# The turn of the first stage in 13 runs of matmuls in place of 17, with the borders between the stages rewritten

## The chip, the cores and the metric

The kernel runs on the 8 cores of one Trainium2 chip. The time is that of the slowest core, in device microseconds (us). In the stages that this case speaks of every core does the same work on the whole sequence; only the softmax attention and what follows it are divided among the cores. Engines are called as in the profile: PE is TensorE (PEld its weight loads), DVE is VectorE, ACT is ScalarE, POOL is GpSimd and SP is the queue that issues the DMAs.

## The reference, cut to what matters

The sequence has 4096 tokens with 256 features. Four layers are added to x one after the other, each on the layer norm of x:

```python
# stage 1: attention with a Taylor feature map, 16 heads, in chunks of 128 tokens
def step(carry, xs):
    S, z = carry
    qi, ki, vi = xs                                   # features 1, x, x*x of queries and keys
    attn = einsum('bhid,bhjd->bhij', qi, ki) * mask
    num = einsum('bhij,bhje->bhie', attn, vi) + einsum('bhid,bhde->bhie', qi, S)
    den = attn.sum(-1) + einsum('bhid,bhd->bhi', qi, z)
    yi = num / (den[..., None] + EPS)
    S = S + einsum('bhjd,bhje->bhde', ki, vi); z = z + ki.sum(2)
    return ((S, z), yi)
x = x + y @ Wo.T
# stage 2: FFN, every input and weight rounded to FP4 in blocks of 16 (fp4_quant_dequant)
x = x + fp4_linear(silu(fp4_linear(n, w_gate)) * fp4_linear(n, w_up), w_down)     # 256 -> 704 -> 256
# stage 3: a state space layer with a scan over the sequence
# stage 4: keys, queries, values; softmax attention, 16 heads; a top-2 mixture of 8 experts
```

## The kernel before

**Stage 1** (`taylor_attention`) works on 32 tiles of 128 tokens. The work on a tile is cut into kinds of steps, and the table `TURN` says in which order PE does them in one turn i, each with the tile i + lag that it works on. In words: `xT` turns the normed x, `qk` and `v` project it to queries, keys and values, `bq` and `bk` turn queries and keys, `a` makes the queries' products, `sc` the scores (two halves), `out` the sum of weights times values and of queries times the state (two halves, 0 and 1), `jn` the new part of the state (three parts), `yT` turns the result and `p` is the output projection. DVE walks a list `STEPS` of its own in the same turns; ACT follows `ORDER`, the list that PE works through. Every engine does its list strictly in order, and semaphores alone tie them together. PE's steps differ in how the array is cut: rows read `128*128`, `128*64`, `64*128`, `64*64` or `128*32`. A run is a stretch of neighbouring steps of one such kind.

The waits that matter below: both halves of `out` write the same PSUM tile `ob`. DVE's `scale` reads it, divides, and counts up `y_done`. `out` of half 1 begins with

```python
                    if 2 * n + half > 0:
                        pe.wait_ge(y_done, 2 * n + half)
```

so it can't begin before DVE's `scale` of half 0 of the same tile is done. DVE's `add_state` part 2 waits for PE's `jn` part 2. The steps `sum_keys`, `products`, `sum_products` and `take_opposite` (the keys' steps) make the keys' features of the next tile, and `project` (`p`) waits for `rest_of_y` of its tile. Results that leave PE for ACT or DVE go through a ring of three PSUM banks: the step that takes a bank waits until the one three places before it in the ring has been read.

In turns 4 to 21 DVE also quantizes one piece of the FFN's weights, `scale_piece` ahead of `scale` of half 0 and `round_piece` behind `norm`. A step of products of fp32 matrices in the kernel is three matmuls, of a high part and a rest (`multiply`, L103 to L105; `multiply_by_columns`, L112, is one).

**Stage 2** (`ffn`) works on the same tiles with a pipeline of quantizing (DVE, ACT, POOL), turning (`turn`, L1333), `gate_up` and `down`. At its start the 18 quantized weight pieces are loaded from DRAM and turned by PE (L1006). **Stages 3 and 4** (`state_space`, `project_keys_values`) begin like stage 2 with the layer norm's statistics over all 32 tiles, which DVE and ACT sum up (L171 to L192), and each stage is a block of its own with a barrier at its end.

Of the kernel before, what the change touches and what calls it, by code (L numbers as in the profile page):

```python
# [13 lines left out]
P = 128  # L14
# [33 lines left out]
CG = 32  # L48

# [146 lines left out]

def taylor_attention(nc, g, a, quantized):
# [23 lines left out]
    COLUMNS = 64  # L221
    KA = 3
# [10 lines left out]
    with Scope(nc, "tay") as st:  # L233
# [10 lines left out]
        ka = [st.sb(f"ka{i}", [P, H, P]) for i in range(2)]  # L244
# [23 lines left out]
        NCONST = 2 * DEEP + 2 + 2 + 2  # L268

# [88 lines left out]
        other_variances, other_roots, other_inverses = layer_stats(g, st, SECOND, NT)  # L358
        transfers, scale_piece, round_piece, normalize_and_finish = quantize_weights(a, st, quantized)
        with nc.Block() as block:  # L360

            @block.sync
            def _(sp):
                load(sp, 0, FIRST)
                load_weights(sp)
                load(sp, FIRST, 2 * SECOND)
                load_output_weight(sp)
                load(sp, 2 * SECOND, NT)
                transfers(sp)

            @block.gpsimd
            def _(pool):
                make_constants(pool)
                rest_of_weight(pool, 3, o_rest)
                rest_of_weight(pool, 4, o_rest)
                normalize_and_finish(pool)

            @block.vector
            def _(dve):
# [109 lines left out]
                def add(n):  # L489
# [4 lines left out]
                    dve.bn_stats(g.six[:, n, :], x)  # L494

                STEPS = [(sum_keys, 1, ()), (products, 1, ()), (sum_products, 1, ()), (rest_of_x, 3, ()),
                         (take_opposite, 1, ()), (scale, 0, (0,)), (add, -1, ()),
                         (keep_causal, 1, (0,)), (add_state, 0, (0,)), (norm, 4, ()), (scale, 0, (1,)),
                         (rest_of_keys, 2, ()), (add_state, 0, (1,)), (keep_causal, 1, (1,)), (rest_of_queries, 2, ()),
                         (add_state, 0, (2,)), (last_products, 3, ()), (rest_of_y, 0, (0,)),  # L500
# [35 lines left out]
            def _(act):  # L536
# [100 lines left out]
            def _(pe):  # L637
# [2200 lines left out]
```

## Time and profile before

| | |
|---|---|
| median of 3 runs (lowest to highest) | 1705.64 us (1693.72 to 1707.01) |
| the profiled execution | 1688.51 us |
| its span on the slowest core, core 0 | 1686.8 us |
| spans of the other cores | 1677.3 to 1681.4 us |
| mean granted TensorE clock | 0.967 to 0.974 of full speed |
| PE busy over the span | 1582.7 us (94%) |
| DVE busy over the span | 1325.8 us (79%) |
| ACT busy over the span | 971.0 us (58%) |
| POOL busy over the span | 392.6 us (23%) |

In the trace stage 1 lies between 0 and 700 us, stage 2 up to 959, stage 3 up to 1182, keys and values up to 1254, the softmax attention up to 1632 and the rest up to the end.

A busy share is an average over stages with different limits. What a change in one stage is worth is read in that stage, from rows with a start and an end.

### The profile page before, as it was taken

The numbers are of one execution on the slowest core, as the hardware profiler recorded it, in microseconds if no ns is written. First come the engines' busy times: TensorE is split into PE (matmuls) and PEld (weight loads), VectorE is DVE, ScalarE is ACT, GpSimd is POOL, SyncE is SP. The second block draws the span as 40 slices with busy tenths as digits, with TensorE's granted clock in tenths as the row PEclk, the third lists the DMA queues.
The fourth block names the chain that finished last, engine by engine and source line by source line (L and its number), as shares of the span: only waits on it lengthen the run. The fifth ranks groups of instructions, "written<-read, shape, count | busy, mean of one in ns | idle before, by whom it ended". The sixth has DMA issues, their size and how long they took to land. (4 is left out here: it accounts for less than half of the span.)

```text
span 1686.8 us, 42308 instructions; the slowest of 8 cores (1677.3 to 1686.8 us)
## 1 busy us (share of the span) xinstructions
PE 1582.7 (94%) x17830; PEld 1179.3 (70%) x17830; DVE 1325.8 (79%) x2183; ACT 971.0 (58%) x1397; POOL 392.6 (23%) x309
## 2 busy tenths in 40 slices
PE   6999999999999999789999889999778999999987
PEld 4788888888888888679999767777763444444433
DVE  6888888888887777568887657778677999999927
ACT  5444444444444444367776565754742777777771
POOL 1100000000000000169998456745100000000001
PEclk9999999999999999789999999999896999999999
DMA  5000000000000000300000000000254333334000
GB/s 167 2 3 15 15 14 14 15 13 14 15 11 2 2 2 3 84 24 1 2 1 1 23 0 1 1 1 1 83 182 57 55 61 61 61 61 64 2 2 13
DMA packets 33996, 48.51 MB, mean 29 GB/s; under 512 B 7000, under 2 KB 25184, under 8 KB 32352
## 3 DMA queue, kind: packets, MB, share of 16 engines
q1 hardware_dynamic: 33808, 45.80, 12.2%
q8 instruction: 143, 2.34, 0.6%
q14 instruction: 45, 0.37, 0.1%
HBM read 32.21 MB, written 12.32 MB: 26 GB/s over the span
## 5 line engine op out<-in xcount | busy, mean ns | idle before, releaser
L2260 DVE TENSOR_REDUCE soft_pm<-soft_ring 128x1 f32<-128x1024 f32 x256 | 310.5, 1223 | 28.9 <-PE soft_ring L2324 22.1
L2246 ACT ACTIVATE x_X<-soft_ring 128x1024 f32<-128x1024 f32 x256 | 262.1, 1025 | 99.8 <-PE soft_ring L2334 96.9
L593 ACT ACTIVATE tay_qaT<-tay_ring 128x512 f32<-128x512 f32 x128 | 69.5, 596 | 179.8 <-PE tay_ring L690 179.7
L2361 PE MATMUL soft_acc<-x_X,x_V 128*32 128x256 f32 x2048 | 164.7, 394 | 1.7 <-ACT x_X L2246 0.8
L603 ACT ACTIVATE tay_pk<-tay_sc 128x1024 f32<-128x1024 f32 x64 | 65.7, 1026 | 91.2 <-PE tay_ob L112 90.9
L2334 PE MATMUL soft_ring<-soft_q,soft_k 50*128 50x512 f32 x384 | 96.0, 496 | 0.0
L2324 PE MATMUL soft_ring<-soft_k,soft_q 48*128 48x512 f32 x384 | 89.2, 463 | 1.9 <-DVE soft_pm L2260 1.9
L2361 PEld LDWEIGHTS soft_acc<-x_X,x_V 128*32 128x32 f32 x2048 | 40.5, 108 | 67.8 <-issue 60.5
L840 POOL TENSOR_TENSOR tay_piece<-tay_piece,tay_inv 128x256 f32<-128x256 f32 (+1 forms) x18 | 11.0, 612 | 314.7 <-DVE tay_inv L836 314.7
L112 PEld LDWEIGHTS tay_jn<-tay_vt,tay_ka 128*64 128x64 f32 x1984 | 65.5, 137 | 22.3 <-issue 18.3
L112 PE MATMUL tay_jn<-tay_vt,tay_ka 128*64 128x65 f32 x1984 | 78.3, 226 | 2.0 <-DVE tay_S L485 2.0
L2334 PEld LDWEIGHTS soft_ring<-soft_q,soft_k 50*128 50x128 f32 x384 | 35.7, 183 | 61.3 <-issue 37.5
L452 DVE SCALAR_TENSOR_TENSOR tay_pk<-tay_pk,tay_mask 128x1024 f32<-128x1024 f32 x64 | 77.6, 1212 | 0.0
L103 PE MATMUL tay_ring<-tay_wo_high,tay_yT_high 128*128 128x256 f32 x256 | 75.7, 296 | 1.5 <-DVE tay_yT_rest L408 1.5
L112 PE MATMUL tay_ob<-tay_vt,tay_pk 128*64 128x65 f32 x2048 | 74.2, 225 | 1.1 <-issue 1.1
L1099 POOL TENSOR_TENSOR ffn_v<-ffn_v,ffn_e 128x960 f32<-128x960 f32 (+2 forms) x37 | 73.5, 1987 | 0.0
L112 PEld LDWEIGHTS tay_ob<-tay_vt,tay_pk 128*64 128x64 f32 x2048 | 65.3, 138 | 10.8 <-issue 6.3
L104 PE MATMUL tay_ring<-tay_wo_rest,tay_yT_high 128*128 128x256 f32 x256 | 72.3, 282 | 0.0
L105 PE MATMUL tay_ring<-tay_wo_high,tay_yT_rest 128*128 128x256 f32 x256 | 72.0, 281 | 0.0
L2223 POOL TENSOR_TENSOR x_U<-x_U,x_be 128x1024 f32<-128x1024 f32 x1 | 2.4, 2378 | 298.6 <-DMA x_g<-in_g 298.6
L112 PE MATMUL tay_ob<-tay_S,tay_qaT 128*64 128x65 f32 x1984 | 69.4, 223 | 0.4 <-DVE tay_SB L485 0.3
L1081 POOL TENSOR_TENSOR ffn_v<-ffn_src,ffn_inv 128x960 f32<-128x960 f32 (+2 forms) x37 | 59.6, 1611 | 43.1 <-DVE ffn_inv L1077 43.1
(419 smaller groups left out, 4682.6 us busy)
## 6 DMA issues: line engine op xcount, KB each, us to landing
soft_k<-k SPq DMA_DIRECT2D x72, 128.0 KB, 4.2
k<-x_parts SPq DMA_DIRECT2D x16, 512.0 KB, 4.1
x_X<-in_x SPq DMA_DIRECT2D x3, 1024.0 KB, 13.9
quantized<-tay_piece SPq DMA_DIRECT2D x18, 128.0 KB, 1.7
ffn_quant<-quantized SPq DMA_DIRECT2D x6, 384.0 KB, 8.0
soft_q<-q SPq DMA_DIRECT2D x72, 32.0 KB, 3.9
x_k<-k SPq DMA_DIRECT2D x18, 128.0 KB, 3.9
x_we<-in_We SPq DMA_DIRECT2D x8, 256.0 KB
```

Source lines behind the costliest of these rows:

```text
L103: pe.matmul(out, a_high, b_high, start=start, stop=False)
L104: pe.matmul(out, a_high, b_rest, start=False, stop=False)
L105: return pe.matmul(out, a_rest, b_high, start=False, stop=stop)
L112: last = pe.matmul(out[c:c + COLUMN_TILE], lhsT[:, c:c + COLUMN_TILE], rhs, start=start, stop=stop, skip_group_check=True)
L452: dve.scalar_tensor_tensor(p, p, 1.0, mask[:, :].unsqueeze(1).to_broadcast([P, HALF, P]), ALU.add, ALU.mult).then_inc(masked, 1)
L593: act.activation(own[:, :, r * PAIR:r * PAIR + PAIR, :], ring[:, BANK["a", n, part], :].rearrange("p (j c t) -> p j c t", j=2, t=P), ACT.S ...
L1099: self.done(pool.tensor_tensor(self.flat(self.w.v), self.flat(self.w.v), self.flat(self.w.e2), ALU.subtract))
L2246: act.activation(pk[:, t % 2, 2 * half:2 * half + 2, :], ring[:, SLOT["sc", t, half], :, :], ACT.Exp).then_inc(exp_done, 1)
L2260: dve.tensor_reduce(pm[h % 2][:, qt, kb:kb + 1], ring[:, SLOT["max", h, qt, kb], :, :], axis=AX.XY, op=ALU.max).then_inc(max_done, 1)
L2324: last = pe.matmul(to[:, r, :], qst[i][rows, qt * P:qt * P + P], kst[i][rows, kb * BLK:kb * BLK + BLK], start=True, stop=True)
L2334: last = pe.matmul(to[:, r, :], kst[h % SLOTS][rows, key:key + P], qst[h % SLOTS][rows, :], start=True, stop=True)
L2361: last = pe.matmul(acc[h % 2][CG * j:CG * j + CG, QUERIES[part]], g.V[:, tile, h, :], pk[:, t % 2, j, QUERIES[part]], start=s == 0 and par ...
```

## The change

**The turn of stage 1.** The table loses four runs: `xT` goes to the end of the turn (and works one tile further ahead, so that the list begins at turn -4), `p` goes from between `out` 0 and `jn` 0 to behind `v`, both halves of `v` follow each other, both `yT` as well, and `bk` and `bq` stand together. In `STEPS` `add` goes behind `last_products`, ahead of part 2 of `add_state`; `rest_of_keys` goes behind `keep_causal` 1. `p` waits for `rest_of_y` by halves. The keys' steps of the last tile, which nobody reads, are left out.

```diff
-        TURN = [("sc", 1, 0), ("xT", 3, 0), ("out", 0, 0), ("p", -1, 0), ("jn", 0, 0), ("a", 1, 0), ("a", 1, 1),
...
+        TURN = [("sc", 1, 0), ("out", 0, 0), ("jn", 0, 0), ("a", 1, 0), ("a", 1, 1),
...
-        ORDER = [(kind, i + lag, part) for i in range(-3, NT + 1) for kind, lag, part in TURN
+        ORDER = [(kind, i + lag, part) for i in range(-4, NT + 1) for kind, lag, part in TURN
...
-                         (take_opposite, 1, ()), (scale, 0, (0,)), (add, -1, ()),
+                         (take_opposite, 1, ()), (scale, 0, (0,)),
...
+                         (last_products, 3, ()), (add, -1, ()), (add_state, 0, (2,)), (rest_of_y, 0, (0,)),
...
-                    pe.wait_ge(y_rest, NY * n + NY)
                     for k in range(KY):
+                        if k % G == 0:
+                            pe.wait_ge(y_rest, NY * n + k // G + 1)
```

PE in the middle of stage 1, one turn before the change, from `out` of half 0 to `out` of half 1 (`tay_ob` is what `out` writes, `tay_wo` and `tay_yT` belong to `p`, `tay_jn` to `jn`, `tay_differ` to `a`, `tay_sc` to `sc`):

```order
L650 MATMUL tay_ring<-all_ident,tay_xn 128x128 x2
L739 MATMUL tay_ob<-tay_SB,tay_qbT 64x2x65 x8
L103 MATMUL tay_ring<-tay_wo_high,tay_yT_high 128x256
L104 MATMUL tay_ring<-tay_wo_rest,tay_yT_high 128x256
...
L105 MATMUL tay_ring<-tay_wo_high,tay_yT_rest 128x256
L112 MATMUL tay_jn<-tay_vt,tay_ka 64x65 x14
L690 MATMUL tay_ring<-tay_qbT_own_high,tay_differ 128x512 x2
L690 MATMUL tay_ring<-tay_qbT_own_rest,tay_differ 128x512 x2
L707 MATMUL tay_sc<-tay_qbT_own_high,tay_kbT_high 128x256 x2
...
L707 MATMUL tay_sc<-tay_qbT_own_high,tay_kbT_rest 128x256 x2
L112 MATMUL tay_ob<-tay_vt,tay_pk 64x65 x16
```

The same place after the change:

```order
L113 MATMUL tay_ob<-tay_vt,tay_pk 64x65 x16
L113 MATMUL tay_ob<-tay_S,tay_qaT 64x65 x16
L775 MATMUL tay_ob<-tay_SB,tay_qbT 64x2x65 x8
L113 MATMUL tay_jn<-tay_vt,z_quant 64x65 x14
L726 MATMUL tay_ring<-tay_qbT_own_high,tay_differ 128x512 x2
L726 MATMUL tay_ring<-tay_qbT_own_rest,tay_differ 128x512 x2
L743 MATMUL tay_sc<-tay_qbT_own_high,tay_kbT_high 128x256 x2
...
L743 MATMUL tay_sc<-tay_qbT_own_high,tay_kbT_rest 128x256 x2
L113 MATMUL tay_ob<-tay_vt,tay_pk 64x65 x16
```

Between the two halves of `out` the 24 matmuls of `p` are gone, and so is `xT` ahead of the first half.

PE from the end of the values' projection to the scores, before:

```order
L105 MATMUL tay_ring<-tay_wv_high,tay_xnT_rest 128x512
L112 MATMUL tay_jn<-tay_vt,tay_ka 64x65 x4
L759 MATMUL tay_jn<-tay_vt,tay_lin 32x65 x16
L769 MATMUL tay_ring<-all_ident,tay_y 128x128 x4
L103 MATMUL tay_ring<-tay_wv_high,tay_xnT_high 128x512
...
L105 MATMUL tay_ring<-tay_wv_high,tay_xnT_rest 128x512
L769 MATMUL tay_ring<-all_ident,tay_y 128x128 x4
L707 MATMUL tay_sc<-tay_qbT_own_high,tay_kbT_high 128x256 x2
```

And after:

```order
L106 MATMUL tay_ring<-tay_wv_high,tay_xnT_rest 128x512
L104 MATMUL tay_ring<-tay_wv_high,tay_xnT_high 128x512
...
L106 MATMUL tay_ring<-tay_wv_high,tay_xnT_rest 128x512
L104 MATMUL tay_ring<-tay_wo_high,tay_yT_high 128x256
L105 MATMUL tay_ring<-tay_wo_rest,tay_yT_high 128x256
...
L106 MATMUL tay_ring<-tay_wo_high,tay_yT_rest 128x256
L113 MATMUL tay_jn<-tay_vt,z_quant 64x65 x4
L795 MATMUL tay_jn<-tay_vt,tay_lin 32x65 x16
L805 MATMUL tay_ring<-all_ident,tay_y 128x128 x8
L686 MATMUL tay_ring<-all_ident,tay_xn 128x128 x2
```

Now the second half of `v` and all of `p` lie ahead of the last part of `jn`, whose end DVE's `add_state` waits for.

DVE from `add_state` part 2 to `scale` of half 0, before (L485 is `add_state`, L421 `last_products`, L408 `rest_of_y`, L426 to L446 the keys' steps, L828 to L836 `scale_piece`, L459 to L466 `scale`, L492 `add`):

```order
L485 SCALAR_TENSOR_TENSOR tay_S<-tay_jn,tay_count,tay_S 128x130
L485 SCALAR_TENSOR_TENSOR tay_SB<-tay_jn,tay_count,tay_SB 32x4x65 x4
L421 TENSOR_TENSOR tay_lin<-tay_lin 128x32x8
L408 TENSOR_TENSOR tay_yT_rest<-tay_ring,tay_yT_high 128x512 x2
L426 TENSOR_REDUCE tay_ksum<-tay_lin 128x16
L433 TENSOR_TENSOR tay_ka<-tay_lin 128x16x112
...
L446 TENSOR_TENSOR tay_ka<-tay_ka,tay_lin 128x16x16
L828 TENSOR_REDUCE tay_inv<-tay_piece 128x16
...
L466 TENSOR_TENSOR tay_y<-tay_ob,tay_rec 128x512
L492 TENSOR_TENSOR x_X<-x_X,tay_ring 128x256
```

And after (L504 is `add_state`, L440 `last_products`, L511 `add`, L427 `rest_of_y`, L445 to L465 the keys' steps, L485 the end of `scale`):

```order
L440 TENSOR_TENSOR tay_lin<-tay_lin 128x32x8
L511 TENSOR_TENSOR x_X<-x_X,tay_ring 128x256
L513 BN_STATS all_six<-x_X 128x6
L504 SCALAR_TENSOR_TENSOR tay_S<-tay_jn,tay_count,tay_S 128x130
L504 SCALAR_TENSOR_TENSOR tay_SB<-tay_jn,tay_count,tay_SB 32x4x65 x4
L427 TENSOR_TENSOR tay_yT_rest<-tay_ring,tay_yT_high 128x512 x2
L445 TENSOR_REDUCE tay_ksum<-tay_lin 128x16
L452 TENSOR_TENSOR z_quant<-tay_lin 128x16x112
...
L465 TENSOR_TENSOR z_quant<-z_quant,tay_lin 128x16x16
L865 TENSOR_REDUCE tay_inv<-tay_piece 128x16
L485 TENSOR_TENSOR tay_y<-tay_ob,tay_rec 128x512
```

`last_products` and `add` went ahead of `add_state`; what lies between it and `scale` is otherwise the same.

**The start of stage 1.** SP loads the 1 MB of `Wo` ahead of x from tile 4 on (before: between tiles 4 to 15 and the rest). ACT makes the high halves of `Wo` at the values' projection of tile 0 (before: of tile 3), and DVE instead of POOL makes the rests, in turn -3. The statistics of tiles 4 to 7 go one or two turns later.

**The end of stage 1.** The quantized weight pieces are loaded into SBUF in the last turn (the memory of `ka` is used again), and the layer norm's statistics of tiles 0 to 30 are summed there, so that stage 2 sums up tile 31 alone.

```diff
+                sp.wait_ge(jn_ready, NJ * (NT - 1))
+                for i, sem in enumerate(g.quant_loaded):
+                    some = slice(i * PER_LOAD, (i + 1) * PER_LOAD)
+                    sp.dma_start(g.quant[:, some, :], quantized[some, :, :].rearrange("n p c -> p n c")
+                                 ).then_inc(sem, 16)
```

**Stage 2.** Weight pieces are turned in pairs: the six pairs of gate and up first, the three of down between the first tiles. The last block of `down` is two matmuls where it was three, 17 in all for a tile instead of 18, and POOL writes the last 64 columns twice in a small instruction of its own. The sums of the statistics for stage 3 are made inside the loop for tiles 0 to 27, with a table load of ACT.

```diff
-                    for k in range(FT):
-                        last = multiply(pe, ps_y[:, 0:D], joinedT[(n + AHEAD) % 2].at(slice(None), k),
...
+                for m in range(NGATES):
+                    turn_weight(pe, m)
+                turn(0)
+                for n in range(NPAIRS - NGATES):
+                    gate_up(n)
+                    turn(n + 1)
+                    turn_weight(pe, NGATES + n)
```

**Stages 3 and 4.** In the same way stage 3 sums only tiles 28 to 31 at its start and the statistics of tiles 0 to 23 for stage 4 in its last block; stage 4 sums tiles 24 to 31 inside its loop. Stage 4's PE turns the second block of x behind the first block's keys. SP sends the last block's keys and queries in the next stage's block (`g.send_last_parts`), so that stage 4's barrier doesn't wait for those DMA issues.

## Rows read from the trace of the kernel before

**Rows 1.** Busy time per engine in two stretches (us, busy, instructions), granted clock, DMA.

```profile
300.00:400.00 100.00, 98.92 (x1661) 82.60 (x1656) 82.85 (x164) 49.03 (x83) 9.27 (x14) 1.00 0.05 15
770.00:930.00 160.00, 160.00 (x1148) 153.64 (x1147) 128.71 (x183) 118.26 (x141) 141.89 (x76) 1.00 0.01 1
```

**Rows 2.** PE in two turns amid stage 1 (start, duration, engine, line, instruction).

```profile
320.53 1.15 PE L112 MATMUL tay_ob<-tay_vt,tay_pk 128*64 128x65 f32 x32
...
329.72 0.66 PE L769 MATMUL tay_ring<-all_ident,tay_y 128*128 128x128 f32 x4
330.13 0.48 PE L103 MATMUL tay_ring<-tay_wv_high,tay_xnT_high 128*128 128x512 f32 x1
...
331.61 0.60 PE L769 MATMUL tay_ring<-all_ident,tay_y 128*128 128x128 f32 x4
...
336.33 0.39 PE L103 MATMUL tay_ring<-tay_wo_high,tay_yT_high 128*128 128x256 f32 x1
...
339.36 1.03 PE L112 MATMUL tay_jn<-tay_vt,tay_ka 128*64 128x65 f32 x28
...
341.69 1.15 PE L112 MATMUL tay_ob<-tay_vt,tay_pk 128*64 128x65 f32 x32
```

**Rows 3.** DVE in the same two turns (weight piece in both).

```profile
329.86 0.35 DVE L485 SCALAR_TENSOR_TENSOR tay_S<-tay_jn,tay_count,tay_S 128x130 f32<-128x130 f32 x1 [0.39 <-PE tay_jn L759]
...
332.13 0.42 DVE L421 TENSOR_TENSOR tay_lin<-tay_lin 128x256 f32<-128x256 f32 x1
...
333.80 0.41 DVE L426 TENSOR_REDUCE tay_ksum<-tay_lin 128x16 f32<-128x256 f32 x1
...
337.06 0.41 DVE L828 TENSOR_REDUCE tay_inv<-tay_piece 128x16 f32<-128x256 f32 x1
...
337.88 0.10 DVE L459 TENSOR_SCALAR tay_den<-tay_ob 128x8 f32<-128x8 f32 x1
...
338.26 0.69 DVE L466 TENSOR_TENSOR tay_y<-tay_ob,tay_rec 128x512 f32<-128x512 f32 x1
```

**Rows 4.** Three waits of PE, at 57, 946 and 1176 us (timeline).

```profile
56.52 0.44 PE L650 MATMUL tay_ring<-all_ident,tay_xn 128*128 128x128 f32 x2 [2.36 <-DVE tay_yT_rest L408]
...
946.23 0.85 PE L1333 MATMUL ffn_t<-all_ident,ffn_quant_out 128*128 128x128 f32 x6 [1.64 <-DVE ffn_joinedT_rest L1238]
...
1175.65 0.39 PE L103 MATMUL ssm_m<-w_w_out_high,ssm_yT_high 128*128 128x256 f32 x1 [2.08 <-POOL ssm_yT_rest L1815]
```

**Rows 5.** A stretch behind each of them (columns as in rows 1).

```profile
57.00:59.00 2.00, 2.00 (x48) 2.00 (x50) 2.00 (x3) 0.53 (x1) 0.00 (x0) 0.63 0.00 0
...
946.00:952.00 6.00, 4.59 (x39) 4.45 (x40) 3.44 (x7) 3.89 (x5) 5.71 (x4) 1.00 0.01 3
1175.00:1180.00 5.00, 4.35 (x24) 4.13 (x25) 4.66 (x8) 0.63 (x1) 2.30 (x2) 0.71 0.00 0
```

**Rows 6.** PE at the start and in the middle of stage 2 (timeline).

```profile
706.71 1.54 PE L1006 MATMUL ffn_gu<-all_ident,ffn_quant 128*128 128x128 f32 x6 [6.19 <-DMA ffn_quant<-quantized]
...
722.19 0.78 PE L103 MATMUL ffn_gu<-f_wgT_high,ffn_joinedT_high 128*128 128x512 f32 x1
...
830.26 0.28 PE L103 MATMUL ffn_y<-f_wdT_high,ffn_joinedT_high 128*128 128x256 f32 x1
...
832.38 1.04 PE L1333 MATMUL ffn_t<-all_ident,ffn_quant_out 128*128 128x128 f32 x8
```

**Rows 7.** PE at the starts of stages 3 and 4, SP at the end of 4.

```profile
963.84 1.97 PE L1488 MATMUL ssm_t<-all_ident,ssm_xn 128*128 128x128 f32 x8 [2.61 <-DVE ssm_xn L1463]
...
1188.51 2.08 PE L2067 MATMUL pj_t<-all_ident,pj_xn 128*128 128x128 f32 x8 [6.65 <-ACT pj_xn L2013]
...
1254.86 1.26 SPq L1922 DMA_DIRECT2D k<-x_parts  x2
```

**Rows 8.** One copy of weights on ACT, one subtraction of that size on DVE.

```profile
48.25 1.06 ACT L331 ACTIVATE tay_wo_high<-tay_raw_o 128x1024 fp32r<-128x1024 f32 x1
...
1191.68 1.23 DVE L1977 TENSOR_TENSOR pj_xnT_rest<-pj_t,pj_xnT_high 128x1024 fp32r<-128x1024 f32 x1 [0.59 <-ACT pj_xnT_high L2022]
```

More of the change, by code:

```diff
@@ new lines, in turn_weights, with numbers, bank, rests_before @@
+    gates = [(w, n) for w in ("wg", "wu") for n in range(0, FT, 2)]
+    downs = [("wd", n) for n in range(FT // 2)]
+    pairs = gates + downs
+    first = {"wg": 0, "wu": FT, "wd": 2 * FT}
+    partner = {"wg": 1, "wu": 1, "wd": FT // 2}
+    dst = {"wg": g.wgT, "wu": g.wuT, "wd": g.wdT}
+    def numbers(m):
+        w, n = pairs[m]
+        return first[w] + n, first[w] + n + partner[w]
+    def bank(m):
+        return banks[m % len(banks)] if m < len(gates) else banks[-1]
+    def rests_before(m):
+        return m - len(banks) + 1 if m < len(gates) else (len(banks) if m == len(gates) else m)
@@ new lines, in turned, with turned_last @@
+    def turned(m):
+        one, two = (pieces[n] for n in numbers(m))
+        w, r0, _, c0, cols = one
+        rows = one[2] + two[2]
+        src = bank(m)[:, 0:(cols + P - 1) // P * rows].rearrange("p (k t) -> p k t", t=rows)
+        k0, whole = c0 // P, cols // P
+        yield src[:, 0:whole, :], dst[w], (slice(None), slice(k0, k0 + whole), slice(r0, r0 + rows))
+    def turned_last(m):
+        one, two = (pieces[n] for n in numbers(m))
+        _, r0, _, _, cols = one
+        rows = one[2] + two[2]
+        return bank(m)[:, cols // P * rows:cols // P * rows + rows], (g.wdT, FT - 1, slice(r0, r0 + rows))
@@ new lines, in turn @@
+    def turn(pe, m):
+        if rests_before(m) > 0:
+            pe.wait_ge(w_rest, rests_before(m))
+        rows = sum(pieces[n][2] for n in numbers(m))
+        for n, column in zip(numbers(m), (0, P)):
+            _, _, count, _, cols = pieces[n]
+            pe.wait_ge(g.quant_loaded[n // PER_LOAD], 32 if cols % P else 16)
+            for k in range(0, cols, P):
+                to = k // P * rows + column
+                last = pe.transpose(bank(m)[:, to:to + count], g.quant[0:count, n, k:k + P], g.ident[0:count, 0:count])
+        last.then_inc(w_turned, 1)
@@ L1028 @@
+    return turn, high, rest, w_rest, len(gates), len(pairs)
 class JointBuffers:
@@ new lines, in _ @@
+                norm(1)
+                weight_high(act, 0)
+                weight_high(act, 1)
+                act.wait_ge(least_ready, 1)
+                units(0)
+                weight_high(act, 2)
+                weight_high(act, 3)
+                norm(2)
+                for m in range(4, NGATES):
+                    weight_high(act, m)
+                highs(0)
+                units(1)
+                norm(3)
+                roots(act)
+                act.preload_act_table(ACT.Silu)
@@ L1317, in _ @@
                     joint(units, i + AHEAD + MULTIPLIED - 1)
[L1318 to L1320 removed]
+                    if i == LAST:
+                        act.preload_act_table(ACT.Sqrt)
+                    if i + AHEAD + MULTIPLIED + 1 < NT:
                         norm(i + AHEAD + MULTIPLIED + 1)
[L1322 to L1323 removed]
+                    next(splitting, None)
@@ L1915, in first_head @@
                                          ).then_inc(came, 16)
-                for i, b in enumerate(SEQ):
+                for i in range(first, last):
+                    b = SEQ[i]
                     for m in range(KD):
```

366 lines of the change are left out of this document (224 added, 142 removed).

## The prediction

> **What bounds the kernel now.** The busy time per engine by stretches comes first. In stage 1 PE is busy 98.92 of 100 us at full clock, DVE 82.85, ACT 49.03; in the middle of stage 2 PE is busy all 160 of 160 us [rows 1]. So PE binds in both, and what shortens PE's work there pays in full as long as nothing else turns up in its place. The timeline of PE gives the length of a turn: `out` of half 1 starts at 320.53 and again at 341.69, 21.16 us later [rows 2]. There are 30 such turns between the first and the last, so 0.1 us in a turn is 3 us of the kernel. Beside it stands DVE's timeline [rows 3]. The reader is to see in both where one engine hands over to the other: DVE begins `add_state` part 2 at 329.86, 0.14 behind the end of PE's `jn` (329.72), and DVE ends `scale` of half 0 at 338.26 + 0.69 = 338.95, while PE needs it at 341.69, when it starts `out` of half 1. There are 2.74 us of slack, and in these 2.74 us PE does `p` and `jn`. At the borders of the stages PE stands still: 6.19 us before 706.71 [rows 6], 2.61 before 963.84 and 6.65 before 1188.51 [rows 7].
>
> **The turn, PE's side.** What a run of its own costs: the 24 matmuls of `p` take 339.36 - 336.33 = 3.03 us, while 18 matmuls of the same size in a row of stage 2 take 832.38 - 830.26 = 2.12, 0.118 each, so 24 would take 2.83 [rows 2, 6]. The start of a run costs up to 0.20. With four runs less PE's own work in a turn falls from 21.16 by 0.5 to 0.8 us, to about 20.4. Over 30 turns that would be -15 to -24 us, if PE still bound.
>
> The Trainium skill says in "TensorEngine Tiling (Array Packing)", section "Key Properties", that a change of the tiling mode drains TensorE. The trace agrees in sign with the 0.20 above; the rule speaks for the change, and what it would give is the first rival below.
>
> **The turn, the loop through DVE.** The edit takes `p` from between the two halves of `out`. That makes a loop bind which had slack before. It goes: end of `jn` part 2 on PE, then on DVE `add_state` part 2, `rest_of_y`, the keys' steps, the piece of weights, `scale` of half 0, then on PE `out` of half 1 (it waits for `y_done`) and everything up to the end of the next `jn` part 2. Both engines are strictly in order, so the loop is a sum. DVE's part from [rows 3]: hand-over 0.14; `add_state` 332.13 - 329.86 = 2.27; `rest_of_y` and the step to it 333.80 - 332.13 - 0.42 = 1.25 (the 0.42 of `last_products` moves ahead of the wait); keys' steps and `rest_of_x` 337.06 - 333.80 = 3.26; piece 337.88 - 337.06 = 0.82; `scale` 338.95 - 337.88 = 1.07; back to PE about 0.1 (an estimate from the 0.14). Sum 8.9, or 8.1 in a turn without a piece. PE's part from [rows 2]: from `out` of half 1 to the end of `jn` part 2 329.72 - 320.53 = 9.19; to it come the second half of `v`, 331.61 - 330.13 = 1.48, and `p`, 3.03, which now lie in this part of the turn; together 13.70, less three run starts (0.1 to 0.2 each, taken 0.15) = 13.25. And `rest_of_keys` now stands behind `keep_causal`, so that `v`, which takes the ring bank that it reads, may wait some 0.2 (an estimate: between 0 and 0.5). The loop is 8.9 + 13.25 + 0.2 = 22.4 us with a piece and 21.5 without. PE would wait 2.0 us in front of `out` of half 1 in each turn with a piece, 1.1 in the others. Before, the same loop had `p` on neither side: its length was 8.8 + 0.42 + 9.19 + 2.74 of slack = 21.15, which is the turn.
>
> Moving `add` costs nothing: it waits for the end of `p`, and PE's `jn` part 2 still has to run before the next step of DVE can start.
>
> So 18 turns with a piece at +1.25 are +22.5 us, 7 further turns at +0.4 are +2.8. In the last two turns PE has less to do and the keys' steps of the last tile (3.26) leave the loop: -3.5, between -5 and 0. The first three turns, in which other work of the start runs beside: +1, between -3 and +4.
>
> **The start of stage 1.** Two copies on ACT (1.06 each) and two subtractions of that size on DVE (1.23 each) [rows 8] now lie ahead of the first turn, where engines wait for each other: 4.6 at most. The 1 MB of `Wo` goes ahead of x, and the tiles from 4 on come later. Between +2 and +7.5, taken +5, since the start is a chain through all engines. **Stage 1 together: 22.5 + 2.8 - 3.5 + 1 + 5 = +28 us**, with ends +18 and +36.
>
> **Stage 2.** At its start PE waits 6.19 for the load of the weights; then 15.5 pass from 706.71 until `gate_up` starts at 722.19 [rows 6]. The load now happens in stage 1's last turn, and only the six pairs of gate and up lie ahead of `gate_up`, whereas the three of down come later. `gate_up` should start about 11 to 12 us earlier. A part is given back, as the first tiles each wait for turning, copying and subtracting: -11, between -13 and -6. One matmul less for each tile is 32 x 0.118 = 3.8, and PE is busy without a gap there [rows 1]; POOL, busy 141.89 of 160, gets a small instruction more: -3.5, between -4 and 0. The sums and a table load in the loop: +1.5, between 0 and +3, since at 946.23 PE already waits 1.64 for DVE [rows 4].
>
> **Stages 3 and 4.** Stage 3's start loses most of the 2.61 and the statistics ahead of it: -3.2; its last block gets them: +1.2. Stage 4's start: the 6.65 us [rows 7] hold about 3.4 of statistics, which go: -3.4; its second turning behind the keys: -0.7; the sums in its loop: +0.5. SP's last DMA issues, 1254.86 + 1.26 = 1256.12 [rows 7], no longer hold the barrier: -1.5. The sum of the four is -7.1, between -10 and -3.
>
> **The borders together: -11 - 3.5 + 1.5 - 7.1 = -20 us**, with ends -26 and -8.
>
> **The sum** is +28 - 20 = +8 us. Against the profiled execution's 1688.5 that is 1696; the median of the three runs lies 17 us above that execution, and the same +8 on it gives 1713. A measurement of this kernel can tell about 1% (17 us) from no change, so the forecast is: no difference, with a small loss in it.
>
> **The rivals.**
> 1. *PE still binds in stage 1.* Then each turn is 20.4: 30 x -0.75 = -22, the start and the ends +2, the borders -20, in all -40, or 1665. For it speaks that PE is the engine with the highest busy share; against it, that the loop above is a sum of durations of rows between waits that stand in the code, and is at least 22.0 with all small terms at their lower ends. It would need `scale` of half 0 to be done before the keys' steps, and the order of DVE after the change shows it behind them. Chance 0.12, together with the case that the borders give far more than I take.
>
>    The Trainium skill names that rule in "Perfetto Trace Analysis", section "Identifying the Most-Contended Engine": find the bottleneck by occupancy and optimize this engine first, though PE's matmul share alone is called a poor measure there. By it this edit, which shortens PE's list, is the right one, and the time is this rival's.
> 2. *The new waits bring PE's clock down* (the side that is slower). A wait of 2.0 us in front of `out` of half 1 in 18 turns lies between two kinds of rows: after the wait of 1.64 the granted clock stayed at 1.00, and after those of 2.36 and 2.08 [rows 4] it was 0.63 over 2 us and 0.71 over 5 us [rows 5], that is, partly at the lower of its two levels (1.2 in place of 2.4 GHz). The second costs 5 x 0.29 = 1.5 us of work, and it would fall into the loop. In all 18 turns: +26, that is 1739; in a third of them +9, that is 1722. For it: the wait is near the rows that fell. Against it: ahead of both of these waits PE had also been idle at other moments, whereas here it is busy for 20 us on either side. Chance 0.17, from 1722 up; it decides when it strikes in more than a third of the turns.
> 3. *The borders give little.* The stages' first tiles are chains over all engines, and a statistic less only shows the next wait; with -8 instead of -20 the time is 1725. Chance 0.10.
>
> The forecast itself, stage 1 longer by 18 to 36 and the borders shorter by 12 to 26, has 0.58; its own range is 1699 to 1730. 0.03 remain for what I don't see, such as a stage 1 that stalls at its start.
>
> **The numbers.** The predicted time is 1713. The range reaches from 1692 to 1734: it takes in the forecast with its ends, rival 3 and the lighter half of rival 2, and leaves out rival 1 and the heavy half of rival 2. Faster by over 1% (below 1689): rival 1 and a little of the forecast's edge, 0.14. Slower by over 1% (above 1723): rival 2, most of rival 3, the upper edge of the forecast, 0.28. Within 1%: 0.58.
>
> **What would show it.** In the profile after, PE waits in front of `out` for DVE's `tay_y` in every turn of the middle, about 2.0 us with a piece and 1.1 without; the distance between two `out` of half 1 is 22.4 and 21.5; PE's busy share there falls from 98.9 to about 91%. If the distance is 20.4, the loop was wrong; if it is over 23 and the granted clock below 1.00, rival 2 is right. In stage 2 the first `gate_up` follows PE's last matmul of stage 1 by about 10 us instead of 6.19 + 15.5 = 21.7, the turn of a `down` has 17 matmuls, and stages 3 and 4 have no idle PE of 2.6 and 6.7 at their starts but about 1 and 3. Most likely to make me wrong are the sizes at the borders and at the start of stage 1, where no row shows the new order.

## The result and the profile after

The changed kernel takes 1716.08 us (median of 8 runs, 1713.58 to 1730.2), the kernel before 1699.68 in the runs taken with it: a ratio, taken round by round, of 1.0131 with a 95% interval of 1.0084 to 1.0178, so slower by 1.3%, some 22 us (16.4 between the two medians). Its profiled execution took 1714.68 us, the span of the slowest core is 1713.0 (core 4), against 1688.51 and 1686.8. The kernel before spread over 21 us in these runs (1687.25 to 1708.25), so the two profiled executions, 26.2 us apart, say more than the ratio. In some executions the cores of one die run at a lower granted clock and take some per cent longer: the ratios leave these out, and where two cores did so for a few turns in the trace of the kernel with the sorted list, its rows are of another core and its turns are counted on the other six. I had forecast 1713 and +8 us: the loop through DVE was the right reason, and the sum was too small by about 14 to 18.

Where the time went is best seen in the last matmul of each stage. These are medians of the eight cores, worked out from the two traces, in us:

| | before | after | difference | forecast |
|---|---|---|---|---|
| start to first `jn` part 3 | 49.9 | 54.3 | +4.4 | +5 |
| first to last `jn` part 3 (30 turns) | 631.2 | 663.3 | +32.1 | +22.8 |
| from there to the end of stage 1 | 16.9 | 20.1 | +3.2 | 0 |
| stage 2 | 256.6 | 245.5 | -11.1 | -13 |
| stage 3 | 222.5 | 220.9 | -1.6 | -2.0 |
| stage 4 | 71.8 | 74.0 | +2.2 | -3.6 |
| its last matmul to the softmax's first | 3.3 | 1.5 | -1.8 | -1.5 |
| from there to the end of the kernel | 429.1 | 430.8 | +1.7 | 0 |

(`jn` part 3 is the one the prediction calls part 2, counted from 0. The last row lies between 428.8 and 431.2 in the ten kernels of this document; I didn't follow it.)

The busy time by stretches, which answers to [rows 1] (columns as there). The second stretch lies in a turn in which the clock fell, the third in the next one.

```profile
300.00:400.00 100.00, 92.54 (x1482) 79.53 (x1484) 73.87 (x149) 43.28 (x75) 7.87 (x12) 0.98 0.04 13
...
361.00:363.00 2.00, 2.00 (x43) 2.00 (x41) 1.97 (x5) 0.37 (x1) 0.00 (x0) 0.50 0.03 8
...
384.00:386.50 2.50, 1.74 (x59) 1.77 (x61) 2.50 (x4) 0.49 (x1) 0.37 (x1) 1.00 0.01 3
```

PE is busy 92.54 of 100 us instead of 98.92, and DVE 73.87 instead of 82.85: no engine is full any more, so it is a chain that binds. PE's timeline of one turn, which answers to [rows 2] (L113 is `multiply_by_columns`, L805 `yT`):

```profile
360.66 1.87 PE L113 MATMUL tay_ob<-tay_vt,tay_pk 128*64 128x65 f32 x32 [1.70 <-issue]
362.26 2.00 PE L113 MATMUL tay_ob<-tay_S,tay_qaT 128*64 128x65 f32 x32
...
369.09 0.50 PE L104 MATMUL tay_ring<-tay_wv_high,tay_xnT_high 128*128 128x512 f32 x1 [0.17 <-DVE tay_kbT_rest L421]
...
371.99 0.28 PE L104 MATMUL tay_ring<-tay_wo_high,tay_yT_high 128*128 128x256 f32 x1
...
374.91 0.45 PE L113 MATMUL tay_jn<-tay_vt,z_quant 128*64 128x65 f32 x8
...
375.89 1.09 PE L805 MATMUL tay_ring<-all_ident,tay_y 128*128 128x128 f32 x8
...
380.66 1.04 PE L113 MATMUL tay_jn<-tay_vt,z_quant 128*64 128x65 f32 x28
...
384.76 1.15 PE L113 MATMUL tay_ob<-tay_vt,tay_pk 128*64 128x65 f32 x32 [1.70 <-issue]
```

DVE in the same turn, which answers to [rows 3] (L421 `rest_of_keys`, L504 `add_state`, L427 `rest_of_y`, L445 the first of the keys' steps, L865 the piece, L478 to L485 `scale`, L471 `keep_causal`):

```profile
368.30 0.74 DVE L421 SCALAR_TENSOR_TENSOR tay_kbT_rest<-tay_ring,tay_count,tay_kbT_high 128x512 fp32r<-128x512 f32 x1
...
376.02 0.35 DVE L504 SCALAR_TENSOR_TENSOR tay_S<-tay_jn,tay_count,tay_S 128x130 f32<-128x130 f32 x1
...
378.30 1.29 DVE L427 TENSOR_TENSOR tay_yT_rest<-tay_ring,tay_yT_high 128x512 fp32r<-128x512 f32 x2
379.50 0.41 DVE L445 TENSOR_REDUCE tay_ksum<-tay_lin 128x16 f32<-128x256 f32 x1
...
382.76 0.41 DVE L865 TENSOR_REDUCE tay_inv<-tay_piece 128x16 f32<-128x256 f32 x1
...
383.59 0.10 DVE L478 TENSOR_SCALAR tay_den<-tay_ob 128x8 f32<-128x8 f32 x1
...
383.97 0.69 DVE L485 TENSOR_TENSOR tay_y<-tay_ob,tay_rec 128x512 f32<-128x512 f32 x1
384.58 1.22 DVE L471 SCALAR_TENSOR_TENSOR tay_pk<-tay_pk,tay_mask 128x1024 f32<-128x1024 f32 x1
```

The reader is to see the loop in the starts. PE's `jn` ends at 375.89. DVE begins `add_state` at 376.02, `rest_of_y` at 378.30, the keys' steps at 379.50, the piece at 382.76, `scale` at 383.59, and ends it at 383.97 + 0.69 = 384.66. PE has no work left before `out`, stands for 1.70 and starts `out` of half 1 at 384.76. The row gives "issue" as what ended the wait, as the profile shows no releaser; the 0.10 between the end of `scale` and the start of `out` names it. There is a second, shorter wait: the values' projection `v` starts at 369.09, 0.05 behind the end of DVE's `rest_of_keys` (368.30 + 0.74 = 369.04), as it takes the ring bank that this step reads. The distance of two turns is 22.57 us with a weight piece and 21.80 without, on every core, apart from a few turns of 24.1 (two on this core: below).

At the end of stage 1 PE waits for the last `yT_rest`, and the lists of DVE and ACT show why (L183 is ACT's root of the variances, L644 its copy of the turned y):

```profile
733.78 0.55 PE L104 MATMUL tay_ring<-tay_wo_high,tay_yT_high 128*128 128x256 f32 x1 [3.31 <-DVE tay_yT_rest L427]
...
735.20 0.41 PE L104 MATMUL tay_ring<-tay_wo_high,tay_yT_high 128*128 128x256 f32 x1
```

```profile
729.64 0.42 DVE L511 TENSOR_TENSOR x_X<-x_X,tay_ring 128x256 f32<-128x256 f32 x1 [1.85 <-PE tay_ring L106]
...
730.55 0.21 DVE L172 TENSOR_TENSOR tay_ln_a<-all_six 128x31 f32<-128x31 f32 x1
...
731.98 0.18 DVE L179 TENSOR_SCALAR tay_ln_v<-tay_ln_a 128x31 f32<-128x31 f32 x1
732.94 1.29 DVE L427 TENSOR_TENSOR tay_yT_rest<-tay_ring,tay_yT_high 128x512 fp32r<-128x512 f32 x2 [0.78 <-ACT tay_yT_high L644]
```

```profile
732.20 0.23 ACT L183 ACTIVATE tay_ln_a<-tay_ln_v 128x31 f32<-128x31 f32 x1 [12.02 <-DVE tay_ln_v L179]
732.33 1.06 ACT L644 ACTIVATE tay_yT_high<-tay_ring 128x512 fp32r<-128x512 f32 x2
```

The seven small sums from 730.55 to 732.16 (L172 to L179) were meant to leave stage 2. Here they hold up the last output projection, and the row of L427 shows that the path goes through ACT: DVE is done with the sums at 732.16 and then waits another 0.78 for ACT's copy. ACT had that copy behind its root, and the root waited for the sums. So the chain is sums, root, copy, `rest_of_y`, `p`. Behind the wait the matmuls of `p` take 0.41 in place of 0.28: the granted clock was at its lower level (0.50 from 733.7 to 739).

PE in stage 2, which answers to [rows 6] (L1058 turns weights, L1479 is the first of the two last matmuls of `down`):

```profile
740.48 1.55 PE L1058 MATMUL ffn_gu<-all_ident,z_quant 128*128 128x128 f32 x12 [1.23 <-PEq L371]
...
748.60 0.77 PE L104 MATMUL ffn_gu<-f_wgT_high,ffn_joinedT_high 128*128 128x512 f32 x1 [2.09 <-DVE ffn_joinedT_rest L1294]
```

```profile
857.09 1.03 PE L1444 MATMUL ffn_t<-all_ident,ffn_quant_out 128*128 128x128 f32 x8
...
863.95 1.03 PE L1444 MATMUL ffn_t<-all_ident,ffn_quant_out 128*128 128x128 f32 x8
```

The wait of 6.19 for the DMA is gone; from the first weight turned to the first `gate_up` 8.1 us pass in place of 15.5, and a tile takes 6.86 us (863.95 - 857.09) in place of 6.98 in the mean of nine tiles.

PE's waits in stage 4 (in all, times, longest), and the waits of ACT in its timeline behind them (L2163 copies the turned block, L2155 norms x, L2192 and L2194 copy the keys). The row of `pj_t` answers to the 1188.51 of [rows 7]:

```profile
PE pj_k L104 <- ACT x_parts L2194: 5.0, 3, 1.8
PE pj_t L2210 <- ACT pj_xn L2155: 3.2, 1, 3.2
```

```profile
1219.90 1.03 ACT L2163 ACTIVATE pj_xnT_high<-pj_t 128x1024 fp32r<-128x1024 f32 x1 [3.59 <-PE pj_t L2210]
...
1222.79 0.66 ACT L2192 ACTIVATE pj_rest<-pj_k,x_bk 128x512 f32<-128x512 f32 x1
...
1224.50 0.68 ACT L2194 ACTIVATE x_parts<-pj_k,x_bk 128x512 fp32r<-128x512 f32 x1
...
1248.87 2.09 ACT L2155 ACTIVATE pj_xn<-x_X,x_shift,all_rstd 128x256 f32<-128x256 f32 x4 [2.67 <-DVE x_shift L200]
```

The first wait of the stage fell from 6.65 to 3.2, and that wait alone is what the stage's start gave. But PE's keys wait 5.0 in all for `x_parts`, which ACT makes, and ACT itself stood for 3.59 and 2.67.

### The profile page after: what moved, and what is told of

Same layout as the page of the kernel before. It is cut to its first block and busy times, and to the rows that moved or that the text cites. A ratio compares the mean times of both kernels' runs of the same rounds, so it can differ in the third digit from the quotient of the medians.

```text
span 1713.0 us, 42293 instructions; the slowest of 8 cores (1704.6 to 1713.0 us)
## 1 busy us (share of the span) xinstructions
PE 1571.5 (92%) x17798; PEld 1181.0 (69%) x17798; DVE 1328.4 (78%) x2209; ACT 970.4 (57%) x1391; POOL 394.3 (23%) x338
## 5 line engine op out<-in xcount | busy, mean ns | idle before, releaser
L627 ACT ACTIVATE tay_qaT<-tay_ring 128x512 f32<-128x512 f32 x128 | 69.5, 595 | 97.7 <-PE tay_ring L726 97.7
L113 PE MATMUL tay_ob<-tay_vt,tay_pk 128*64 128x65 f32 x2048 | 75.4, 227 | 42.3 <-issue 42.3
L113 PEld LDWEIGHTS tay_ob<-tay_vt,tay_pk 128*64 128x64 f32 x2048 | 67.3, 140 | 52.3 <-issue 48.0
L644 ACT ACTIVATE tay_yT_high<-tay_ring 128x512 fp32r<-128x512 f32 x64 | 34.7, 594 | 113.4 <-PE tay_ring L805 113.4
L511 DVE TENSOR_TENSOR x_X<-x_X,tay_ring 128x256 f32<-128x256 f32 x32 | 13.5, 421 | 107.7 <-PE tay_ring L106 107.7
L113 PEld LDWEIGHTS tay_jn<-tay_vt,z_quant 128*64 128x64 f32 x1984 | 65.5, 137 | 20.8 <-issue 16.8
L113 PE MATMUL tay_jn<-tay_vt,z_quant 128*64 128x65 f32 x1984 | 78.3, 226 | 0.0
L471 DVE SCALAR_TENSOR_TENSOR tay_pk<-tay_pk,tay_mask 128x1024 f32<-128x1024 f32 x64 | 77.8, 1215 | 0.4 <-ACT tay_pk L637 0.4
L113 PE MATMUL tay_ob<-tay_S,tay_qaT 128*64 128x65 f32 x1984 | 71.2, 224 | 0.3 <-DVE tay_SB L504 0.3
```

Source lines behind the costliest of these rows:

```text
L113: last = pe.matmul(out[c:c + COLUMN_TILE], lhsT[:, c:c + COLUMN_TILE], rhs, start=start, stop=stop, skip_group_check=True)
L471: dve.scalar_tensor_tensor(p, p, 1.0, mask[:, :].unsqueeze(1).to_broadcast([P, HALF, P]), ALU.add, ALU.mult).then_inc(masked, 1)
L627: act.activation(own[:, :, r * PAIR:r * PAIR + PAIR, :], ring[:, BANK["a", n, part], :].rearrange("p (j c t) -> p j c t", j=2, t=P), ACT.S ...
```

## The experiments

Eight kernels. The edits shown are cut ("...") to the lines that matter. "Distance" is that of two turns of stage 1 with and without a weight piece.

**The old turn with everything else of the change.** `TURN`, the start of `ORDER`, `STEPS` and the wait of `p` are those of the kernel before:

```diff
-        TURN = [("sc", 1, 0), ("out", 0, 0), ("jn", 0, 0), ("a", 1, 0), ("a", 1, 1),
+        TURN = [("sc", 1, 0), ("xT", 3, 0), ("out", 0, 0), ("p", -1, 0), ("jn", 0, 0), ("a", 1, 0), ("a", 1, 1),
...
```

> The changed kernel with the old order of PE's and DVE's steps in stage 1 (17 runs, p between the halves of out); all the rest of the change stays. Loop theory (the regrouped order puts p, all of v and DVE's keys' steps and weight piece into one loop through y_done): the distance of two turns goes back from 22.57 and 21.80 to 21.15, stage 1 gets 30 to 34 us shorter than in the changed kernel, and the time is 0.990 to 0.998 of the kernel before, because the borders save about 12 and the start of stage 1 costs 5. Rival (what costs is the new start, the new end and stage 4, not the turn): the distance stays near 22, or stage 1 gets shorter by less than 15.

```profile
300.00:400.00 100.00, 98.89 (x1611) 82.84 (x1612) 83.75 (x167) 47.96 (x82) 8.86 (x14) 1.00 0.05 15
```

Measured: 0.9946 (0.9931 to 0.9962) of the kernel before. The distances are 21.2, PE is busy 98.89 of 100 us, and stage 1 ends at 699.2 in place of 738.0. Without the regrouping the change is a gain of half a per cent: the rival is out. The first `jn` comes at 51.4, so of the 4.4 us at the start 1.5 come from the moved output weight and, as the next run shows, 3 from the new order.

**The new turn alone, in the kernel before.** The same edit the other way round.

> The kernel before with the new order of PE's and DVE's steps in stage 1 alone, the borders untouched. Loop theory: distances of 22.6 with a weight piece and 21.8 without, +27 to +34 us, 1.016 to 1.020 of the kernel before. The rival that fewer runs help and only the borders hurt: below 1.00. Clock rival: in one or two turns of each core a distance of 24.1, as in the changed kernel.

```profile
300.00:400.00 100.00, 92.39 (x1475) 78.96 (x1475) 73.59 (x149) 43.45 (x75) 7.88 (x12) 0.98 0.05 13
```

Measured: 1.022 (1.0207 to 1.0234), distances 22.6 and 21.8: the two experiments together say the regrouping costs 1.9 (from 0.9946 to 1.0131) to 2.2% and the borders give back 0.5 to 0.9%. The ratio is a little above what I expected, as I had left out the longer start (first `jn` at 52.9 instead of 49.9); the falls of the clock came as expected, one or two on each core, 15 in the 144 turns with a piece of the eight cores.

**DVE's `scale` ahead of the keys' products.** The changed kernel, with DVE's list alone altered. `rest_of_keys` goes forward too, ahead of `add_state` 1 and `keep_causal` 1:

```diff
-                STEPS = [(sum_keys, 1, ()), (products, 1, ()), (sum_products, 1, ()), (rest_of_x, 3, ()),
-                         (take_opposite, 1, ()), (scale, 0, (0,)),
+                STEPS = [(sum_keys, 1, ()), (rest_of_x, 3, ()), (scale, 0, (0,)), (products, 1, ()),
+                         (sum_products, 1, ()), (take_opposite, 1, ()), (keep_causal, 1, (0,)), (add_state, 0, (0,)),
...
```

> The changed kernel with DVE's list alone altered: scale of half 0 stands ahead of products and the other keys' steps (3.3 us) and of the weight piece (0.8), and rest_of_keys ahead of add_state 1 and keep_causal 1 as before the change; PE's 13 runs stay. Loop theory: PE no longer waits 1.7 and 1.0 us in front of out of half 1; what binds next is DVE's own chain to rest_of_keys, which v waits for, so distances of about 21.3 with a piece and 20.5 without, 28 to 36 us less than the changed kernel, 0.992 to 0.998 of the kernel before. If scale wasn't what out waits for, the distances stay at 22.6 and 21.8.

```profile
300.00:400.00 100.00, 95.23 (x1590) 82.39 (x1589) 82.67 (x164) 47.62 (x81) 14.12 (x15) 1.00 0.05 15
```

```profile
349.31 1.04 PE L113 MATMUL tay_jn<-tay_vt,z_quant 128*64 128x65 f32 x28 [0.97 <-DVE tay_S L504]
```

```profile
343.24 0.69 DVE L485 TENSOR_TENSOR tay_y<-tay_ob,tay_rec 128x512 f32<-128x512 f32 x1
343.85 2.02 DVE L452 TENSOR_TENSOR z_quant<-tay_lin 128x1792 f32<-128x1792 f32 x1
...
348.48 0.68 DVE L504 SCALAR_TENSOR_TENSOR tay_S<-tay_jn,tay_count,tay_S 128x455 f32<-128x455 f32 x1
```

Measured: distances 21.4 and 20.6, as expected, and 0.9986 (0.9974 to 0.9997), short of the range. `out` no longer waits, so `scale` was what it waited for. What binds next isn't what I had named: not `v` on `rest_of_keys`, but `jn` part 1 (349.31, 0.97 of wait) on `add_state` of part 0 (L504 at 348.48), which now stands behind the keys' steps, as all parts of `jn` write the same PSUM tile. The time beyond the turns was also more than I took: the end of stage 1 stays long (20.5 from the last `jn`).

**DVE's list sorted by who waits for whom.** The same kernel, with this order of `STEPS`: `rest_of_x`, `sum_keys`, `scale` 0, `add_state` 0, `products`, `keep_causal` 0, `scale` 1, `keep_causal` 1, `rest_of_keys`, `sum_products`, `take_opposite`, `norm`, `add_state` 1, and the rest as in the changed kernel.

```diff
+                STEPS = [(rest_of_x, 3, ()), (sum_keys, 1, ()), (scale, 0, (0,)), (add_state, 0, (0,)),
+                         (products, 1, ()), (keep_causal, 1, (0,)), (scale, 0, (1,)), (keep_causal, 1, (1,)),
+                         (rest_of_keys, 2, ()), (sum_products, 1, ()), (take_opposite, 1, ()), (norm, 4, ()),
...
```

> As the last one, with DVE's list sorted by who is waited for first: rest_of_x, sum_keys, scale 0, add_state 0, products, keep_causal 0, scale 1, keep_causal 1, rest_of_keys, and only then sum_products, take_opposite, norm, add_state 1. Loop theory: neither out nor v waits, PE binds again and the distance is its own work with 13 runs, 20.3 to 20.7 in all turns, 45 to 53 us less than the changed kernel, 0.981 to 0.988 of the kernel before. If PE's own 13-run turn is longer than I hold (run starts cost nothing), the distance is 21.0 or more.

The rows are those of core 2.

```profile
300.00:400.00 100.00, 100.00 (x1725) 86.74 (x1722) 88.53 (x171) 48.69 (x83) 11.64 (x15) 1.00 0.04 14
```

```profile
343.70 0.17 DVE L478 TENSOR_SCALAR tay_den<-tay_ob 128x8 f32<-128x8 f32 x1 [0.55 <-PE tay_ob L774]
...
344.14 0.69 DVE L485 TENSOR_TENSOR tay_y<-tay_ob,tay_rec 128x512 f32<-128x512 f32 x1
```

```profile
340.94 1.15 PE L113 MATMUL tay_ob<-tay_vt,tay_pk 128*64 128x65 f32 x32
...
345.90 1.15 PE L113 MATMUL tay_ob<-tay_vt,tay_pk 128*64 128x65 f32 x32
...
361.32 0.86 PE L113 MATMUL tay_ob<-tay_vt,tay_pk 128*64 128x65 f32 x22
```

Measured: 0.984 (0.9813 to 0.9866), distance 20.38 in all turns (361.32 - 340.94, both `out` of half 0), PE busy 100 of 100 us. DVE's `scale` now ends at 344.83, 1.07 us before `out` needs it at 345.90, and no wait is left on PE. So the 13 runs do what they should, 21.15 - 20.38 = 0.77 us less in a turn, as soon as DVE's list lets them. About 0.2 of it isn't PE's work but a wait: before the change PE stood 0.22 in front of `xT`, for a ring bank that DVE's `rest_of_y` reads, and this row of the kernel before shows it:

```profile
333.34 0.44 PE L650 MATMUL tay_ring<-all_ident,tay_xn 128*128 128x128 f32 x2 [0.22 <-DVE tay_yT_rest L408]
```

The 20.4 is the price of my first rival, under an order in which it holds. Against the kernel with `scale` alone ahead, DVE's list changed in more than one place, so this run shows that the order of the list is what counts, and not the weight of each move.

**Stage 4, the turning.** The changed kernel with one thing undone:

```diff
-                    if 0 < i < len(SEQ) - 1:
+                    if i + 1 < len(SEQ):
                         turn(i + 1)
...
-                    if i == 0:
-                        turn(1)
```

> The changed kernel with one edit in stage 4 undone: PE turns the second block of x ahead of the first block's keys again. Theory A (ACT's list has the copy of the second turned block ahead of the copies of the first block's keys, so turning later delays these, and the second block's keys wait 1.7 us for them): that wait goes, the stage takes 72 to 73 us instead of 74.0. Theory B (the edit saved 0.7 as I predicted): the stage takes 74.5 or more.

```profile
PE pj_k L104 <- ACT x_parts L2194: 3.3, 2, 1.8
```

Measured: the stage takes 72.1 us instead of 74.0, and PE's waits for `x_parts` fall from 5.0 to 3.3. Theory A holds. The kernel ran once, so only the stage is compared, not the whole time.

**Stage 4, the turning and the statistics one block earlier.**

```diff
-                    if i == 1:
+                    if i == 0:
                         variances(dve)
-                    if i == 3:
+                    if i == 2:
                         inverses(dve)
```

> As the last one, and the statistics of tiles 24 to 31 in stage 4 each one block earlier (sums behind block 0, roots behind 1, inverses and shift behind 2). Theory: ACT's norm of block 6, which waited 2.7 us for the shift and passed it on to PE's keys (1.8 us), waits for nothing; the stage takes 67 to 69 us against 74.0 in the changed kernel and 71.8 before, 0.997 of the changed kernel's time. Rival: the sums only stand in the way of DVE elsewhere, and the stage stays above 71.

```profile
PE pj_k L104 <- ACT x_parts L2194: 1.4, 1, 1.4
```

Measured: the stage takes 69.6, just above what I expected, and one wait of 1.4 is left, as before the change. The ratio to the kernel before is 1.0147 (1.0128 to 1.0166), which can't be told from the changed kernel's 1.0131 (1.0084 to 1.0178): the 4.4 us can be read in the stage, while the whole time, in which the start and stage 1 differ by 2 us between executions (stage 1 ended at 740.2 here), doesn't show them.

**The end of stage 1.** The sums over tiles 0 to 30 go behind `rest_of_y` of tile 31 on DVE, and the root behind the copies on ACT, of which this is the line:

```diff
...
-                    if (kind, n, part) == ("yT", NT - 1, 0):
+                    if (kind, n, part) == ("p", NT - 1, 0):
                         sum_roots(act)
```

> The changed kernel with the sums over tiles 0 to 30 at the end of stage 1 moved behind both rest_of_y of tile 31, and the roots on ACT behind its copies. Theory: p of tile 31 no longer waits the 1.7 us of these sums; from the last jn to the last matmul of the stage it takes 18 to 19 us instead of 20.4. Rival (the wait comes from both halves of y being turned together at the end, not from the sums): 20 or more.

```profile
733.99 1.29 DVE L427 TENSOR_TENSOR tay_yT_rest<-tay_ring,tay_yT_high 128x512 fp32r<-128x512 f32 x2 [0.18 <-ACT tay_yT_high L642]
735.19 0.21 DVE L172 TENSOR_TENSOR tay_ln_a<-all_six 128x31 f32<-128x31 f32 x1
...
734.82 0.36 PE L104 MATMUL tay_ring<-tay_wo_high,tay_yT_high 128*128 128x256 f32 x1 [1.07 <-DVE tay_yT_rest L427]
```

Measured: 16.4 us from the last `jn` to the end of the stage in place of 20.1, better than expected; PE's wait is 1.07 in place of 3.31. `rest_of_y` (L427) now stands ahead of the sums (L172). The 3.7 us are more than the wait: 2.2 are the wait, and 1.4 are the matmuls of `p` behind it, 2.8 us in place of 4.2 in the median of the cores, as the granted clock stayed at 1.00 on all eight where it had fallen on six. The rival is out, and the kernel with the new turn alone, which has the new order without the sums, bears that out: 16.1 us there. About 1.2 of the 3.7 come back in stage 2, which takes 246.7 in place of 245.5. The kernel ran once, so its whole time isn't compared. Both lists were altered together; the rows of the changed kernel (L179, L183, L644, L427) are what shows that the path went through ACT.

**All of these together:** the sorted list, both edits of stage 4 and that at the end of stage 1.

> The changed kernel with DVE's sorted list of the run before (scale first), the earlier statistics and turning in stage 4 and the later sums at the end of stage 1, all together. If each acts on its own stage alone: 45 to 50 us less from the turns, 5 to 6 from stage 4, 1 to 3 from the end of stage 1, so 0.977 to 0.983 of the kernel before. If stage 4 and the end of stage 1 give nothing, 0.984 as with the sorted list alone.

```profile
300.00:400.00 100.00, 100.00 (x1696) 86.82 (x1694) 88.55 (x171) 49.97 (x85) 11.64 (x15) 1.00 0.05 14
```

```profile
347.19 1.15 PE L113 MATMUL tay_ob<-tay_vt,tay_pk 128*64 128x65 f32 x32
...
360.46 1.09 PE L802 MATMUL tay_ring<-all_ident,tay_y 128*128 128x128 f32 x8
```

Measured: 0.9749 (0.9731 to 0.9767) of the kernel before, slightly more of a gain than the 0.977 to 0.983 that I expected, with a profiled execution of 1648.21 us. Stage 1 ends at 672.2 (738.0 in the changed kernel, 698.2 before), stage 4 takes 69.5. It beats both kernels.

## Why the prediction was right, and where it was short

**The loop through DVE** is shown, by its waits in the trace, by the old turn (1.0131 to 0.9946) and by moving DVE's `scale` ahead, which leaves PE's order as it is. The term for DVE was 8.9 and measured 8.87 (384.76 - 375.89). The term for PE was 13.25 + 0.2 and measured 22.57 - 8.87 = 13.70. Its two parts can be told apart: with no wait on PE, in the kernel with everything together, the same stretch from `out` of half 1 to the end of `jn` part 2 takes 360.46 - 347.19 = 13.27. So the work was as forecast, with its three run starts less, and the other 0.43 is the wait of `v` behind `rest_of_keys`, which I had put at 0.2, between 0 and 0.5. A turn with a piece cost +1.41 instead of +1.25 and one without +0.65 instead of +0.4, together some 5 us. One reading beside it was wrong: in the 2.74 us ahead of 341.69 PE doesn't do "`p` and `jn`", but the last 0.41 of `p` (it began at 336.33), `jn`, `a` and `sc`. The loop sum doesn't use it.

**The first rival** (PE still binds, 1665) did not come. Its price was right. Its condition, `scale` ahead of the keys' steps, was in the right place but not enough: with it alone the distances were 21.4 and 20.6, since `add_state` of part 0 behind the keys' steps then held up `jn`. The Trainium skill's rule in "Perfetto Trace Analysis", "Identifying the Most-Contended Engine", is to optimize the engine of the highest occupancy first. By PE's matmul share (98.92) it points to this edit; by the share of PE's weight loads, to which the section turns for TensorE, PE (82.60) stands level with DVE (82.85) [rows 1]. The trace shows the edit losing, because a chain over both engines had only 2.74 us of slack.

**The second rival** (the clock) was no either-or. It came in 9 of the 144 turns with a piece (eight cores, 18 turns), at 1.55 us each, in the trace of core 4 twice: behind the wait ahead of 360.66 the granted clock was 0.50 over 2 us, the lower level, and the matmuls from 362.26 take 2.00 where those of another turn take 1.10 to 1.14. Two such turns are 3 us on the slowest core. It is far from the third of the turns that I had named as its point of decision.

**The first three turns** cost 3.2 us (66.1 to 69.3 in the median core), where I took +1; **the last two** -3.6 (-3.5).

**The start** cost +4.4 (+5), and that it fits is luck. I had put all of it down to the copies and subtractions of `Wo` and its load; the two runs show 1.5 for these and 3 for the new order of the turn, which I had at nothing here.

**The end of stage 1** is a step that failed: I took it as 0, and the sums that I booked as gone from stage 2 came back, through ACT's root and copy, as a wait of 3.31 in front of the last `p`. The run with sums and root moved shows 3.7 us, of which 1.4 are the lower clock behind the wait. So stage 1 grew by 39.8 us in the median (698.2 to 738.0), beyond the end of +36 that I gave for it.

**Stage 2** gave -11.1 (-13). The first `gate_up` follows stage 1's last matmul by 9.6 us in place of 20.4, so -10.7, as forecast (-11). The tiles from there on gave -0.1, where I had -3.5 + 1.5 = -2: a tile is shorter by 0.12, 3.8 us in all, and as much is lost at the loop's two ends. **Stage 3** gave -1.6 (-2.0).

**Stage 4** is the other step that failed. I had -3.4, -0.7 and +0.5, in all -3.6, and it came to +2.2. The -3.4 came: the stage's first matmul follows stage 3's last by 3.5 us in place of 6.9. "Its second turning behind the keys: -0.7" was wrong in sign and cost 1.9 (74.0 to 72.1 with it undone): ACT's list has the copy of the second turned block ahead of the copies of the first keys, so ACT stood for 3.59 (1219.90) and the next keys waited. "The sums in its loop: +0.5" was too small: ACT's norm of block 6 waited 2.67 for the shift (1248.87), that passed on to PE, and 2.5 us go when the sums come a block earlier (72.1 to 69.6). Another 1.2 us of the stage stay open.

So in the medians of the cores the kernel grew by 29 us and not by 8. The miss is 9.3 us in the turns (some 5 of them in the two distances, 1.7 in the clock in the mean of the cores and 3 on core 4, 2 in the first three turns), 3.2 at the end of stage 1, 5.8 in stage 4, 1.9 in stage 2 and 1.7 behind stage 4. Nearly all of these go one way, so they didn't cancel. That 1716.08 lies so near the 1713 is luck of another kind: I had added 17 us for what the median lies above the profiled execution, and in the changed kernel that is 1.4 (1716.08 - 1714.68).

## What to carry to other kernels

Before an engine's list is regrouped to save run starts, follow for every wait in it the loop that closes over the other in-order engine, and add the durations on both sides: a step that is taken from between two uses of one PSUM tile takes its time out of the slack of whoever frees that tile (here `p`, 3.03 us, and half of `v`, 1.48, out of 2.74). If the slack is smaller than the step, the other engine's list has to be sorted anew in the same edit: first what is waited for, then what is only needed a turn later. The same holds for statistics that are moved to where an engine "has time": what counts is who stands behind them in that engine's list, and in the list of every engine that waits for them, as ACT did here.

## What the runs showed of the hardware

With a wait of PE of 1.70 us in each turn of 22.6 us, the granted clock fell to the lower level in some turns and not in others of the same kind: in 9 to 15 of 144 in the five kernels with that wait. In the kernels without it, it fell in none of these turns (in that with the sorted list, on the six cores counted). Each fall cost 1.55 us.

At the end of stage 1 the same could be read on all cores. Behind a wait of 3.31 us in front of the last `p` the clock was at the lower level for part or all of `p` on 33 of 40 cores (five kernels). Behind one of 1.50 us it was so on 4 of 8 cores in the kernel before and on 7 of 8 in that with the old turn. Behind one of at most 1.07 us it was so on none of 24 (three kernels). `p` took 2.8 us at full clock and up to 5.1 at the lower level.
